# Where the normalised tile is turned in the rounds with inverse transforms of a Hyena and adapter kernel

## What was changed

The transposes of the normalised tile keep their lag of 4. In odd rounds they are issued behind the inverse transforms and ahead of the adapter product; in even rounds they stay where they were. No other engine's program is edited.

```diff
+                def turn_z_behind_conv(b, t):
+                    if t % 2:
+                        turn_z(b, t)
+
+                def turn_z_behind_adapt(b, t):
+                    if t % 2 == 0:
+                        turn_z(b, t)
+
...
-                pipelined(pe, B, T, [(conv_pair, 0), (turn_w, 0), (adapt, 5), (turn_z, 4), (turn_o, 1), (project, 2)])
+                pipelined(pe, B, T, [(conv_pair, 0), (turn_w, 0), (turn_z_behind_conv, 4), (adapt, 5), (turn_z_behind_adapt, 4), (turn_o, 1), (project, 2)])
```

## The program it belongs to

```python
def _hyena_fwd(x, ...):                      # D_MODEL = 512, ORDER = 2
    proj = (x @ in_proj_w + in_proj_b).reshape(B, L, C, ORDER + 1)
    v = proj[..., 0]
    x_branches = [proj[..., i] for i in range(1, ORDER + 1)]
    v = short_conv(v, short_w) + short_b     # depthwise, three taps
    coefs = (gelu(gelu(pos @ fw1 + fb1) @ fw2 + fb2) @ fw3 + fb3).reshape(L, C, ORDER)
    v_fft = jnp.fft.rfft(v, n=2 * L, axis=1)
    for i in range(ORDER):
        h_fft = jnp.fft.rfft(coefs[:, :, i], n=2 * L, axis=0)
        conv = jnp.fft.irfft(v_fft * h_fft[None], n=2 * L, axis=1)[:, :L, :]
        output = x_branches[i] * conv
    return output @ out_w + out_b

x = x + _hyena_fwd(_layernorm(x), ...)
z = _layernorm(x)
x = x + einsum('k,kod,bsd->bso', weights, W[ids], z) + einsum('k,ko->o', weights, b[ids])
```

## Where the time went without the edit

| What | Value |
|---|---|
| median of 3 runs | 2357.94 us |
| profiled execution | 2358.15 us, span 2356.3 us |
| mean granted TensorE clock | 0.991 |
| PE busy | 2299.8 us (98%) |
| DVE busy | 1530.4 us (65%) |
| ACT busy | 845.5 us (36%) |
| POOL busy | 930.3 us (39%) |
| DVE in slices 24 to 39 | 7 to 8 tenths |

### One profiled run, no edit

How to read it: one execution, slowest core, us unless ns; L and a number is a source line. 1 busy time by engine, 2 the same in 40 slices (tenths; PEclk the granted TensorE clock), 3 DMA queues, 4 the chain that set the end, 5 groups by cost and what they waited for, 6 DMA issues and landing times.

```text
span 2356.3 us, 39735 instructions
## 1 busy us (share of the span) xinstructions
PE 2299.8 (98%) x12804; PEld 1620.2 (69%) x12804; DVE 1530.4 (65%) x2180; ACT 845.5 (36%) x1152; POOL 930.3 (39%) x1183
## 2 busy tenths in 40 slices
PE   8899999999999999999999969999999999999998
PEld 2577777777777777444454437777777777777776
DVE  7644434444443434477777747888888888888886
ACT  5444344344344444344444422222222222222222
POOL 2222222222222222000000036777777777777774
PEclk9999999999999999999999979999999999999999
DMA  9645454555455556599999988766666666666653
GB/s 296 201 148 179 143 165 149 184 170 183 137 170 171 162 194 254 214 350 361 353 353 358 372 295 252 209 181 177 178 178 178 178 178 176 179 172 181 177 174 101
DMA packets 180517, 496.60 MB, mean 211 GB/s; under 512 B 19419, under 2 KB 19740, under 8 KB 159332
## 3 DMA queue, kind: packets, MB, share of 16 engines
q1 hardware_dynamic: 150756, 395.10, 53.2%
q10 hardware_dynamic: 29696, 100.68, 11.8%
HBM read 276.27 MB, written 219.43 MB: 210 GB/s over the span
## 4 chain that ended last, share of the span: by engine, by line
PE 54%; DVE 2%; issue 2%; DMA 1%; ACT 0%; DVEq 0%; POOL 0%; POOLq 0%; SPq 0%
PE m_psW L1043 7%; PE m_psA L1026 6%; PE b_psF L183 6%; PE b_psC L1341 5%; PE b_psF L184 5%; PE b_psO L184 5%; PE b_psO L183 5%; PE b_psO L185 5%; PE b_psF L185 5%; PE b_psP L1355 2%; PE b_psT L1372 2%; DVE m_m L1114 2%; DMA spec<-wide_out 0%; DMA b_fin<-spec 0%; DVE b_corr L1405 0%
## 5 line engine op out<-in xcount | busy, mean ns | idle before, releaser
L1114 DVE TENSOR_TENSOR m_m<-m_psA,m_spec 128x1024 f32<-128x1024 f32 x256 | 295.4, 1215 | 110.8 <-PE m_psA L1026 109.1
L771 POOL TENSOR_TENSOR vl<-v,vh 128x512 fp32r<-128x512 f32 x128 | 165.2, 1291 | 390.2 <-ACT vh L729 390.2
L1305 ACT ACTIVATE b_zh<-b_psT 128x512 fp32r<-128x512 f32 x128 | 76.6, 598 | 637.7 <-PE b_psT L1372 637.7
L1043 PE MATMUL m_psW<-m_m,mats 64*64 64x512 f32 x2048 | 251.7, 589 | 0.0
L1026 PE MATMUL m_psA<-m_xin,mats 64*64 64x512 f32 x1536 | 208.4, 599 | 10.4 <-DVE m_m L1114 6.9
L872 DVE TENSOR_TENSOR gto<-psG,bgr 128x512 f32<-128x512 f32 x128 | 87.5, 684 | 195.5 <-PE psG L185 195.3
L183 PE MATMUL psV<-wvh,nth 128*128 128x512 f32 x512 | 213.6, 417 | 0.6 <-DVE ntl L853 0.6
L183 PE MATMUL b_psO<-woh,b_oh 128*128 128x512 f32 x512 | 212.2, 414 | 0.0
L183 PE MATMUL b_psF<-wfh,b_zh 128*128 128x512 f32 x512 | 207.7, 406 | 2.8 <-DVE b_zl L1434 2.8
L729 ACT ACTIVATE vh<-v 128x512 fp32r<-128x512 f32 x128 | 80.9, 632 | 341.3 <-DVE v L865 341.3
L184 PE MATMUL b_psO<-wol,b_oh 128*128 128x512 f32 x512 | 201.8, 394 | 0.0
(11 more groups left out here) (137 smaller groups left out, 4663.0 us busy)
## 6 DMA issues: line engine op xcount, KB each, us to landing
spec<-wide_out SPq DMA_DIRECT2D x64, 1024.0 KB, 9.3
spec<-wide_out ACTq DMA_DIRECT2D x64, 1024.0 KB, 9.3
b_fin<-spec SPq DMA_DIRECT2D x128, 512.0 KB, 4.8
m_xin<-spec SPq DMA_DIRECT2D x30, 2048.0 KB, 11.8
xg<-in_L_attn_x_dram SPq DMA_DIRECT2D x64, 512.0 KB, 6.3
gate_d<-gto SPq DMA_DIRECT2D x32, 1024.0 KB, 3.9
b_gin<-gate_d SPq DMA_DIRECT2D x128, 256.0 KB, 3.8
b_xin<-in_L_attn_x_dram SPq DMA_DIRECT2D x256, 128.0 KB, 3.3
```

Source lines behind the costliest of these rows:

```text
L771: pool.tensor_tensor(vl[:, t % 2], v[:, t % 2], vh[:, t % 2].bitcast(F32), ALU.subtract).then_inc(v_lo, 1)
L1043: mm = pe.matmul(psW[pair % 2][half[slot], q, :], ws[slot][half[q]], m[half[q], pair % RM, part, slot, :], start=part == 0, stop=part == 1)
L1114: dve.tensor_tensor(m[:, (k - 2) % RM, part], psA[k % RA][:], spec[:, par, part], ALU.mult).then_inc(m_done, 1)
```

## Forecast, written ahead of the run

The prediction took TensorE to bound the last stage. A saving of 0.08 us in each of 64 odd rounds, 5 us in all, with nothing from ScalarE and VectorE, gave 2353 us, range 2346 to 2360.

## Timing with the edit

The kernel needs nearly the same time, 0.2% less.

The kernel after takes 2353.88 us (median of 17 runs, 2351.86 to 2358.68), the kernel before in the same rounds 2359.15 us; the ratio is 0.998 with a 95% interval of 0.9973 to 0.9986. That is 3.3 to 6.4 us less, a small gain but clear of noise.

The account below looks back on a forecast made before the run.

Parts of the forecast that it names:

- TensorE's stream alone counts: Last stage: PE is at 9 tenths and more in every slice, so only the length of TensorE's own stream counts.
- about 1.9 us of slack: Odd rounds: the tile is normalised at 1815.29, the transforms end near 1817.2, so the earlier transposes need not wait.
- The seam behind the transforms: Odd rounds: the first product behind the transforms costs about 0.20 us extra; transposes there take over about half and more.
- The sum, 64 times 0.08: Steady saving over the 64 odd rounds: 0.08 us each, 5 us in all; full saving 12.8 us, least none.
- Comes earlier and shortens nothing: ScalarE's and VectorE's work on the turned tile comes earlier but saves nothing, since TensorE does not wait for it.
- The way to slower: Transposes take over all 0.20 and the lone group costs 0.10 more: 6 us, 2364 us; slower by over 0.2%: chance 0.12.

## Looking back

### Why the time was right and half of its reason was not

**The main cause.** The gain of 3.3 to 6.4 us has two parts of about the same size. The first is in the steady rounds, where TensorE's own stream became a little shorter: a pair of rounds falls from 14.81 to 14.78 us, 1.98 us over the 61 pairs of the profile. With the new order in all rounds but the last two odd ones, and so with that part alone, the kernel took 2355.89 us against 2359.02 us (0.9986, interval 0.9977 to 0.9995). The second is at the end of the kernel, where no transforms and few products are left. There TensorE waited twice, 1.41 us each, for the split of the tile it had just turned. Now the last tile is turned ahead of the adapter product of the tile before it, its split runs behind that product, and one wait of 1.50 us is left (of the last turn, for the split of the tile before it, as `psT` is one buffer). The stretch from the start of the last transforms to the start of the last single product falls from 32.87 to 31.14 us. With the new order in the last two odd rounds alone the kernel took 2356.25 us against 2359.02 us (0.9989, 0.998 to 0.9998). The two parts make 3.7 us, inside the interval; the medians lie 5.3 us apart, the two profiled spans 4.3 us. Of the 4.3 us, 0.55 us lies ahead of the steady rounds. Up to that point the untouched kernel and the one with only the end changed have the same program and yet differ by 1.4 us (1415.35 and 1413.97 us), so 0.55 us is within the scatter.

**TensorE's stream alone counts: right in the steady rounds, wrong in the last slice.** The forecast read PE as 9 tenths and more in every slice of the last stage. In the page before, the last of the 40 slices has 8, and that slice holds the two waits of 1.41 us (VectorE, given as 7 to 8 tenths, has 6 there). After, PE has 9:

```profile
PE   8899999999999999999999969999999999999998
PE   8899999999999999999999969999999999999999
```

From 1400 to 2300 us the reading holds: TensorE waited for the normalised tile once, for 0.9 us, before and after. That the tile can be turned earlier was right too, with one size off. The forecast left about 1.9 us of slack between the tile's normalising and its turn in odd rounds, of a former 7; measured from the end of the one to the start of the other it was 5.0 us before, on average, and is 2.3 us after.

**The seam behind the transforms: its own size came out, from a guess.** The first product behind the inverse transforms cost 0.20 us extra in the profile's chain of work (0.43 against 0.23). The forecast was that transposes take over half of that and more, for a saving of 0.08 in each odd round; no row gave the 0.08, it was a choice between none and 0.20. In the chain they took over 0.15 (0.59 against 0.44 for the four), which leaves 0.05. By starts, that is from the first start of a block of products or transposes to the first start of the next block, the adapter product fell from 2.897 to 2.839 us and the transposes from 0.435 to 0.414, together 0.079. Both seams are an exit from products on halves of the array: before the first whole-array weight load PEld, TensorE's weight loading, stood idle for 0.81 us in the profile before (ahead of the product) and 0.81 us after (ahead of the transposes). The Trainium skill, "TensorEngine Tiling (Array Packing)", section "Key Properties", says that a change of the tiling mode drains the engine. The trace agrees in so far as the idle load path stands ahead of whatever comes first behind the transforms, and the change left it at 0.81 us.

**The sum, 64 times 0.08, was wrong: a term was missing.** The two output products of a pair became slower, from 2.832 to 2.854 and from 2.909 to 2.938 us, and gave back 0.051 of 0.084. This left 0.033 for a pair and 2 us in all, not 5. The share of the odd round comes with taking the groups of transposes apart: with the transposes of the normalised tile put into the middle of the adapter product, so that the gated tile's also stand alone between products, the odd round's output product took 2.854 us too, and the even round's stayed at 2.909. The share of the even round, 0.029, has no shown cause. It is there in every kernel in which the transposes stand behind pairs of transforms (2.931 to 2.938 us), and splitting the tile later on ScalarE left it at 2.931. The trace does show where it lies. The step into the next transforms is 0.318 us before and after. But before, the steps between the starts of this product's single matmuls are down at 0.227 us from the fourth on; after, they lie between 0.224 and 0.236 from the second to the tenth, and no wait of TensorE stands there.

**The seam as a fixed price does not carry over.** With one transform in each round, and so twice the seams, the transposes behind every transform left a round at 7.573 us, to the last digit shown: the adapter product and the transposes gave 0.037 us there and the output product took 0.037 back.

**"Comes earlier and shortens nothing": wrong at the end.** The forecast said that the earlier work of ScalarE and VectorE on the turned tile is worth nothing, since TensorE does not wait for it. That holds for the steady rounds it was read from. In the last rounds TensorE did wait, 2.8 us in all before and 1.5 us after. The gain of 1.7 us that the forecast had put at nothing made up for much of the 3 us by which it had set the steady gain too high. So it is by luck that the forecast of 2353 us, 5 below the 2357.94 known then, came out next to the measured 2353.88.

**The way to slower did not come about.** The forecast's way to a longer time was that the group of transposes that now stands alone between products costs 0.10 us more. Alone, the group takes 0.353 us by starts instead of 0.356; what became slower is the product behind it, by 0.022.

### What to carry to other kernels

When an engine's stream is full, reordering it can move a seam more than it removes it: here 0.084 us of a pair was saved and 0.051 came back elsewhere. Sum all blocks of the period from start to start, also those that the change doesn't touch: a neighbour can give most of the saving back. Read the last rounds of a software pipeline on their own, too, since waits that are hidden in the steady rounds stand open where the pipeline drains; an order that turns the last tile ahead of the product of the one before is worth 1.7 us here without touching the steady rounds. And two small errors of opposite sign can hide behind a right total, so test the terms and not the sum.

### What the runs showed that I had not expected

- The steady rounds repeat to a hundredth of a microsecond: all pairs but the first are within 0.002 us of 14.780 after and of 14.813 before. Differences of 0.03 us in a pair can be read from one profile, while the runs of one kernel scatter by 5 to 8 us.
- Behind each group of transposes it is not only the first product that is slower. With the transposes of the normalised tile inside the adapter product the steps of the odd round's output product are 0.314, 0.235, 0.233, 0.236, 0.224, 0.231, 0.236 us and so on, and settle at 0.227 after ten. I did not find what the slow steps wait for.
- Splitting the turned tile behind the gated one on ScalarE in odd rounds, with ScalarE busy for 25 of 100 us (1700 to 1800), cost 15.8 us against the kernel before, though TensorE had the order of the kernel after. VectorE (82 of 100 us busy) lost 2.12 us in one odd round waiting for a tile split that came late, and the next gate was late for TensorE.
